# A vision tower with routed experts: turned expert tiles, split contractions in the second attention, squares added before they are summed, and patch weights in four pieces

### Which function is being tuned?

```python
D = 192                                   # 64 images of 3x96x96, 36 tokens each
h = tok(x)                                # shifted 16x16 patches: layernorm over 3840, times gamma, @ W, + b
h = h + attn0(layernorm(h))               # 12 heads of 16, one selection per image
# ffn0: 8 experts, top 2, each token through two of them
for e in range(E):                        # w1: (8, 192, 768), w2: (8, 768, 192)
    h_e = gelu(x @ w1[e] + b1[e], approximate=False)
    out = out + (h_e @ w2[e] + b2[e]) * we[..., e:e + 1]
# attn1: 12 heads of 64
qkv = einsum('bpv,havn->bhapn', x, w_qkv) # contraction over 192
# ffn1: 16 experts, top 4, and a shared one
```

### Which lines change?

The expert tiles are turned: the product with w1 makes the hidden values with the hidden index on the partitions, so that the activation (now six, each with its bias as a column) leaves them ready for the second product, and the six transposes and the copy behind them are gone. The 192 inputs are split as 128 and 64, and the 64 rows are held twice, on the lower and the upper half of the partitions. An expert's part of w1 is copied to a fixed place ahead of its tile. The second attention's products split their contraction in the same way. The squares of a patch pair are added up from eight blocks to two by VectorE before the product with the counts; the features are laid out so that one count column serves all blocks. The patch weights come in four pieces, each waited for by itself.

```diff
         def _(sp):
             sp.dma_start(ident[:, :], ident_c).then_inc(s_const, 16)
-            for t, d in ((arena1[0:KP, 0:A_W], tok_w), (tg[0:KP, :, :], tok_g), (tbe[0:KP, :, :], tok_be),
-                         (tb_row[0:1, :], tok_b), (cnt[0:KP, :, :], tok_cnt)):
+            for t, d in ((tg[0:KP, :, :], tok_g), (tbe[0:KP, :, :], tok_be), (tb_row[0:1, :], tok_b), (cnt[0:KP, :, :], tok_cnt)):
                 sp.dma_start(t, d).then_inc(s_tokw, 16)
+            for c in range(KB // 2):
+                sp.dma_start(arena1[0:KP, c * 2 * NS * D:(c + 1) * 2 * NS * D], tok_w[:, c * 2 * NS * D:(c + 1) * 2 * NS * D]
+                             ).then_inc(s_tw[c], 16)
 
             def load_patches(g):
                 sp.dma_start(xp[g % XB][0:KP, :, :].rearrange("p k r -> p (k r)"), x[g, :, :]).then_inc(s_x[g % XB], 16)
 
-            for g in range(XB):
-                load_patches(g)
+            load_patches(0)
+            load_patches(1)
             for t, d in ((wqkv_t[0:HW, :, :], wqkv), (wqkv_t[HW:HW + 1, 1, :], bqkv), (wo_t[0:HW, :, :], wo),
                          (wo_t[HW:HW + 1, 1, :], bo), (selw_t[0:HW, :, :], sel_w),
                          (selb_t[0:R, :], sel_b), (temp_t[0:R, :], temp), (cmask[0:R, :], cmask_c),
                          (later[0:R, :], later_c), (earlier[0:R, :], earlier_c), (rtab[0:R, :], rtab_c),
                          (hmask[0:HW, :], hmask_c)):
                 sp.dma_start(t, d).then_inc(s_w0, 16)
...
+            for t, d in ((w1qkv, wqkv1), (wqkh, wqkh1), (wvh, wvh1), (wo1_t[:, :, :], wo1), (bmask[0:R, :], bmask_c)):
                 sp.dma_start(t, d).then_inc(s_w4, 16)
...
@@ -797,7 +821,19 @@
                 if r == NP - 1:
                     dispatch0(u, 1)
 
+            def expert_weights0(t):
+                e = pool.value_load(etab0[t:t + 1, 0:1], min_val=0, max_val=E0 - 1)
+                if t >= 2:
+                    pool.wait_ge(s_hp, t - 1)
+                pool.tensor_copy(w1s[t % 2], w1_t[:, bass.ds(e * F0, F0)]).then_inc(s_w1s, 1)
+
+            pool.wait_ge(s_tab0, TAB0)
+            pool.wait_ge(s_w1, 16 * (E0 + 2))
+            expert_weights0(0)
+            expert_weights0(1)
             for t in range(NT):
+                if t + 2 < NT:
+                    expert_weights0(t + 2)
                 pool.wait_ge(s_dst0, t + 1)
                 pool.wait_ge(s_yt0, t + 1)
                 pool.indirect_dma_start(rows_y0, bass.IndirectOffsetOnAxis(dst0[t % 4][:, :], 0),
...
             def gelu(t):
                 act.wait_ge(s_hp, t + 1)
-                if t:
-                    act.wait_ge(s_hTp, t)
-                act.activation(hg[:, :].rearrange("p (b f) -> p b f", b=2), ps[:, 1:3, 0:F0 // 2], ACT.Gelu).then_inc(s_hg, 1)
+                act.wait_ge(s_b1c, t + 1)
+                if t >= 2:
+                    act.wait_ge(s_yp, t - 1)
+                for m in range(FB0):
+                    act.activation(hT0[t % 2][:, m, :], bank[1 + 2 * (t % 2) + m % 2][:, m // 2 * TS:(m // 2 + 1) * TS], ACT.Gelu,
+                                   bias=b1c[t % 2][:, m:m + 1]).then_inc(s_hg, 1)
...
             def queries1(p):
-                for n in range(3):
-                    act.wait_ge(s_qkp, 6 * p + n + 1)
+                for c, n in enumerate((0, 2, 1)):
+                    act.wait_ge(s_qkp, 6 * p + c + 1)
                     act.activation(qT[p % 2][:, 2 * n:2 * n + 2, :], bank[4 + n][:, 0:2 * PH].rearrange("p (m r) -> p m r", m=2),
                                    ACT.Copy, scale=float(D1) ** -0.5).then_inc(s_qc, 1)
 
             def keys1(p):
-                for n in range(3):
-                    act.wait_ge(s_qkp, 6 * p + n + 4)
+                for c, n in enumerate((0, 2, 1)):
+                    act.wait_ge(s_qkp, 6 * p + c + 4)
...
         def _(dve):
 
-            dve.wait_ge(s_tokw, 5 * 16)
-            for k in range(KB):
-                dve.tensor_scalar(weff[0:KP, k, 0:D], tw[0:KP, k, 0, :], tg[0:KP, k, 0:1], None,
-                                  ALU.mult).then_inc(s_weff, 1)
-            for j in range(1, NS):
-                for k in range(KB):
-                    dve.wait_ge(s_weff, KB * (j - 1) + k + 1)
-                    dve.scalar_tensor_tensor(weff[0:KP, k, 0:D], tw[0:KP, k, j, :], tg[0:KP, k, j:j + 1],
-                                             weff[0:KP, k, 0:D], ALU.mult, ALU.add).then_inc(s_weff, 1)
+            dve.wait_ge(s_tokw, 4 * 16)
+            for c in range(KB // 2):
+                dve.wait_ge(s_tw[c], 16)
+                for k in (2 * c, 2 * c + 1):
+                    dve.tensor_scalar(weff[0:KP, k, 0:D], tw[0:KP, k, 0, :], tg[0:KP, k, 0:1], None,
+                                      ALU.mult).then_inc(s_weff, 1)
+                for j in range(1, NS):
+                    for k in (2 * c, 2 * c + 1):
+                        dve.wait_ge(s_weff, 2 * NS * c + 2 * (j - 1) + k % 2 + 1)
+                        dve.scalar_tensor_tensor(weff[0:KP, k, 0:D], tw[0:KP, k, j, :], tg[0:KP, k, j:j + 1],
...
+            def half_sums0(e):
+                n = 2 * e % XB
+                dve.wait_ge(s_xsq, 2 * e + 2)
+                dve.tensor_tensor(xsqs[0:KP, n:n + 2, 0:KB // 2 * R], xsqs[0:KP, n:n + 2, 0:KB // 2 * R],
+                                  xsqs[0:KP, n:n + 2, KB // 2 * R:KB * R], ALU.add).then_inc(s_fold, 1)
+
+            def quarter_sums0(e):
+                n = 2 * e % XB
+                dve.wait_ge(s_fold, 2 * e + 1)
+                dve.tensor_tensor(xsqs[0:KP, n:n + 2, 0:KB // 4 * R], xsqs[0:KP, n:n + 2, 0:KB // 4 * R],
+                                  xsqs[0:KP, n:n + 2, KB // 4 * R:KB // 2 * R], ALU.add).then_inc(s_fold, 1)
 
...
+                if e + 1 < NP:
+                    half_sums0(e + 1)
                 if e < NP:
                     embedded0(e)
+                if e + 1 < NP:
+                    quarter_sums0(e + 1)
...
                 dve.wait_ge(s_tTp, t + 1)
                 if t >= 2:
                     dve.wait_ge(s_hp, t - 1)
-                dve.tensor_copy(xt0[t % 2][0:HW, :, :], bank[0][0:HW, 0:2 * TS].rearrange("p (k r) -> p k r", k=2)).then_inc(s_tT, 1)
-
-            def tile_hidden0(t):
-                dve.wait_ge(s_hTp, t + 1)
-                if t:
-                    dve.wait_ge(s_yp, t)
-                dve.tensor_copy(hTt.rearrange("p (b m) r -> p b (m r)", b=2), ps[:, 3:5, 0:3 * TS]).then_inc(s_hT, 1)
-
-            def tile_out0(t):
+                dve.tensor_copy(xt0[t % 2].rearrange("p k r -> p (k r)"), bank[(0, 7)[t % 2]][:, 0:2 * TS]).then_inc(s_tT, 1)
+
+            def tile_expert0(t):
                 e = dve.value_load(etab0[t:t + 1, 0:1], min_val=0, max_val=E0 - 1)
+                if t >= 2:
+                    dve.wait_ge(s_hg, FB0 * (t - 1))
+                dve.tensor_copy(b1c[t % 2][:, :], b1_t[:, bass.ds(e * FB0, FB0)]).then_inc(s_b1c, 1)
+                if t >= 2:
+                    dve.wait_ge(s_hp, t - 1)
+                dve.tensor_copy(w1hs[t % 2], w1h_t[:, bass.ds(e * (F0 // 2), F0 // 2)]).then_inc(s_w1hs, 1)
                 dve.wait_ge(s_xi0[t % NX0], 16 * (t // NX0 + 1))
+                if t >= 4:
+                    dve.wait_ge(s_yt0, t - 3)
+                dve.tensor_copy(gt0[t % 4][:, :], xin0[t % NX0][:, bass.ds(e + DX, 1)]).then_inc(s_gt0, 1)
+                if t >= 4:
+                    dve.wait_ge(s_ys0[t % 4], 16 * (t // 4))
+                dve.tensor_copy(dst0[t % 4][:, :], xin0[t % NX0][:, bass.ds(e + (DX + E0), 1)]).then_inc(s_dst0, 1)
+                return e
+
+            def tile_out0(t, e):
                 if t >= 2:
                     dve.wait_ge(s_yt0, t - 1)
-                dve.tensor_copy(gt0[t % 2][:, :], xin0[t % NX0][:, bass.ds(e + D, 1)]).then_inc(s_gt0, 1)
-                if t >= 4:
-                    dve.wait_ge(s_ys0[t % 4], 16 * (t // 4))
-                dve.tensor_copy(dst0[t % 4][:, :], xin0[t % NX0][:, bass.ds(e + (D + E0), 1)]).then_inc(s_dst0, 1)
-                dve.wait_ge(s_gt0, t + 1)
                 dve.wait_ge(s_yp, t + 1)
-                dve.tensor_tensor(yb0[t % 2][:, :], bank[5][:, 0:D], b2_t[:, bass.ds(e * D, D)], ALU.add).then_inc(s_yb0, 1)
-
+                dve.tensor_tensor(yb0[t % 2][:, :], bank[5 + t % 2][:, 0:D], b2_t[:, bass.ds(e * D, D)], ALU.add).then_inc(s_yb0, 1)
+
...
+                    dve.tensor_scalar(xn[s][0:R, 0:D], h[0:R, 2 * p + s, :], mvh[p % 2][0:R, s, 0:1], rsh[p % 2][0:R, s:s + 1],
+                                      ALU.subtract, ALU.mult)
+                    dve.tensor_scalar(xn[s][0:R, D:2 * KA], h[0:R, 2 * p + s, KA:D], mvh[p % 2][0:R, s, 0:1],
+                                      rsh[p % 2][0:R, s:s + 1], ALU.subtract, ALU.mult).then_inc(s_xn1, 1)
...
         def _(pe):
 
-            pe.wait_ge(s_tokw, 5 * 16)
+            pe.wait_ge(s_tokw, 4 * 16)
             pe.wait_ge(s_c0, 1)
             pe.matmul(bank[6][0:1, 0:D], ones[0:1, 0:1], tb_row[0:1, :], start=True, stop=False)
```

(247 more changed lines are left out.)

79 lines of the change are left out of this document (41 added, 38 removed).

### What does the profiler show before the change?

How to read it: one execution, slowest core, us unless ns; L and a number is a source line. 1 busy time by engine, 2 the same in 40 slices (tenths; PEclk the granted TensorE clock), 3 DMA queues, 4 the chain that set the end, 5 groups by cost and what they waited for, 6 DMA issues and landing times.

```text
span 1203.3 us, 22951 instructions
## 1 busy us (share of the span) xinstructions
PE 1053.0 (88%) x6733; PEld 894.9 (74%) x6733; DVE 586.2 (49%) x2014; ACT 387.0 (32%) x1303; POOL 497.9 (41%) x829
## 2 busy tenths in 40 slices
PE   5899999998659999999389999999996453999995
PEld 2889998997438777777378888888885443888885
DVE  4244546455323333333445666776554122666658
ACT  1122332232102222222135565555553010444420
POOL 1113545554521111111232235777767564566630
PEclk9878988897569999999789999999998565999998
DMA  6131223207411111111200000420002014545546
GB/s 227 49 98 50 65 71 110 70 18 179 124 57 42 36 42 38 38 39 38 75 23 12 12 12 25 120 82 27 27 31 76 26 40 122 141 137 140 137 142 194
DMA packets 50352, 90.06 MB, mean 75 GB/s; under 512 B 12665, under 2 KB 36549, under 8 KB 49818
## 3 DMA queue, kind: packets, MB, share of 16 engines
q1 hardware_dynamic: 37368, 62.34, 18.2%
q0 software_dynamic: 12480, 24.91, 6.4%
q10 hardware_dynamic: 384, 1.34, 0.4%
HBM read 61.90 MB, written 32.01 MB: 78 GB/s over the span
## 4 chain that ended last, share of the span: by engine, by line
PE 72%; POOL 10%; DVE 6%; issue 5%; DMA 3%; ACT 2%; SPq 1%; DVEq 0%; POOLq 0%; ACTq 0%
PE ps L2084 9%; PE ps L2103 7%; PE ps L1873 7%; PE ps L2140 6%; PE ps L2343 5%; POOL rows_x L914 4%; PE ps L2358 4%; PE ps L2148 3%; PE ps L1878 3%; PE ps L2095 2%; PE ps L2183 2%; PE ps L2158 2%; POOL arena L921 2%; PE ps L2332 2%; PE ps L1989 2%
## 5 line engine op out<-in xcount | busy, mean ns | idle before, releaser
L803 POOL DMA_INDIRECT rows_y<-arena,dst x43 | 41.6, 968 | 205.8 <-ACT arena L1095 201.6
L2084 PE MATMUL ps<-arena 96*128 (+1 forms) x344 | 120.2, 492 | 0.0
L960 POOL DMA_INDIRECT rows_y<-arena,dst x87 | 84.2, 968 | 64.3 <-issue 42.0
L1135 ACT ACTIVATE arena<-arena,nmx 108x108 f32<-108x108 f32 x264 | 97.4, 372 | 9.5 <-DVE nmx L1672 9.5
L914 POOL DMA_INDIRECT rows_x<-arena,pos x88 | 88.9, 1011 | 27.6 <-issue 22.7
L2103 PE MATMUL ps<-arena 128*128 x516 | 91.0, 326 | 1.8 <-DVE arena L1526 1.8
L1513 DVE COPY arena<-ps 128x768 f32<-128x768 f32 x43 | 41.1, 957 | 99.2 <-PE ps L2095 99.2
L2084 PEld LDWEIGHTS ps<-arena 96*128 96x128 f32 (+1 forms) x344 | 62.8, 193 | 35.6 <-issue 1.8
L1873 PE MATMUL ps<-arena 126*108 126x193 f32 x352 | 85.0, 404 | 3.2 <-issue 1.8
L2103 PEld LDWEIGHTS ps<-arena 128*128 128x128 f32 x516 | 82.8, 190 | 2.3 <-issue 2.1
L1873 PEld LDWEIGHTS ps<-arena 126*108 126x108 f32 x352 | 73.4, 220 | 8.7 <-issue 6.4
(11 more groups left out here) (288 smaller groups left out, 2319.4 us busy)
## 6 DMA issues: line engine op xcount, KB each, us to landing
arena<-rows_x SPq DMA_DIRECT2D x87, 112.0 KB, 2.0
arena<-in_x SPq DMA_DIRECT2D x22, 425.2 KB
arena<-in_w SPq DMA_DIRECT2D x16, 576.0 KB, 6.1
arena<-rows_y SPq DMA_DIRECT2D x21, 324.0 KB
arena<-rows_x SPq DMA_DIRECT2D x43, 104.0 KB, 1.9
arena<-in_tok_w SPq DMA_DIRECT2D x1, 3780.0 KB
yl<-rows_y SPq DMA_DIRECT2D x21, 162.0 KB
rows_x<-in_pad_c SPq DMA_DIRECT2D x24, 112.0 KB
```

Of the source, the lines that this page charges most:

```text
L960: pool.indirect_dma_start(rows_y1, bass.IndirectOffsetOnAxis(dst1[t % NO][:, :], 0), yt1[t % NO][:, :], None).then_inc(s_ys[t % NO], 16)
L1135: ex = act.activation(p1[g % 2][0:R, head_at(n), :], sm[0:R, n, :], ACT.Exp, bias=nmx[g % 2][0:R, n:n + 1], accum_out=den[g % 2][0:R, head ...
L2084: mm = pe.matmul(bank[1 + b][:, 0:F0 // 2], xt0[t % 2][0:HW + k, k, :], w1_t[0:HW + k, :, :, :].rearrange("p e k f -> p (e k f)") [:, bass ...
```

### How long did it take before?

| what | us |
|---|---|
| median of 3 runs | 1197.28 |
| the profiled execution | 1205.07 |
| its span in the trace | 1203.3 |
| TensorE busy in the span | 1053.0 (88%) |
| VectorE, ScalarE, GpSimd busy | 586.2, 387.0, 497.9 |
| mean granted TensorE clock | 0.897 |

### What did the forecast say?

TensorE was taken to bound the kernel everywhere but the head. Gains of 12 (head) + 20 (squares) + 45 (tiles) + 26 (second attention) = 103 off 1197, minus some 8 for clock and filling, gave 1102 us, range 1070 to 1142.

### Faster or slower?

The kernel now needs 5.8% less time.

The changed kernel took 1127.98 us, the median of 4 runs (1124.94 to 1138.65). The kernel before took 1197.74 us, the median of 4 runs too (1196.38 to 1205.22). The ratio is 0.942, with a 95% interval of 0.935 to 0.950: 70 us less. The two profiled executions lie further apart, 1123.9 against 1203.3 us of span, since that of before was among its slowest runs and that of the changed kernel among its fastest.

The account below looks back on a forecast made before the run.

Parts of the forecast that it names:

- a lower clock: Whole kernel: some 8 us of the 103 us of gains lost to lower clock and filling of the stages.
- the turned expert tiles: Expert tiles: transposes go, first product gets cheaper; about 1.1 us off the 5.42 us period, 45 us over 43 tiles.
- The squares: Embedding and first attention: a quarter of the squares' records stays, 2.4 us less for 11 pairs, 26 us, 20 kept.
- The second attention, the step that failed: Second attention: shorter queries, keys and values save 3.5 us for each of 11 pairs, 38 us, of which 26 kept.
- A quarter goes: Second attention, per pair: a quarter of 48 query and key records, 2.2 us, and of 16 value records, 1.3 us.
- the softmax chain: Second attention: this chain will show through, so only 26 of the 38 us are kept.
- The head: Head: products on patch-weight pieces run while the rest lands, so the first embedding comes some 12 us earlier.
- the way to slower: Expert tiles: GpSimd's weight copy and scatter, with VectorE's copy, exceed the tile; 6.2 us a tile, 1215 us; slower 0.03.

### Why was the prediction right, and where its sum was off?

The forecast was 1102 us, with 1070 to 1142 as its range; 1128 was measured. The change is faster by 5.8%, and the range held it. The sum had 103 us of gains less 8 for a lower clock. A stage's length times its mean granted clock is about its length at full speed, and by this measure the gains were 79 us, and some 10 of them were lost to the clock, whose mean went from 0.90 to 0.887. Of the 26 us between forecast and result, 13 lie in the second attention, 5 in the expert tiles, 3.5 in the head, and 1 or 2 each in the squares, the passage from the first attention to the tiles, and the clock.

**The main cause: the turned expert tiles.** With the rest of the change undone or made as costly as before, the kernel took 1161.8 us beside 1204.1 for the kernel before, 42 of 70 us. The tile stage takes 216.8 to 217.1 us instead of 255.4 in every trace of the tile as changed. The step was right: TensorE is never idle in a tile, so what leaves it leaves the time, and the six transposes and a quarter of the first product leave it. The period of a tile went from 5.42 to 4.57 us, 0.85 less where 1.1 was forecast, and the stage got 38 us shorter where 45 were. The term left out was the passage between full-height products (contracting over 128 partitions) and half-height ones (over 64): about 0.1 us on each side of each, 0.39 a tile. With the short products made in full height the tile took 4.85 us, which is 0.67 more for the lost pairing less this 0.39. The Trainium skill, TensorEngine Tiling (Array Packing), section Tiling Modes, states that changing the tiling mode drains TensorE. The trace agrees in that each change costs time, 0.39 us for the two in a tile.

**The squares.** Forecast: three quarters of 32 records a pair go, 26 us, and 20 are kept because the stretch has waits. The stage got 22 us shorter, and 17.4 longer again with the additions alone undone; by length times clock it is 19 to 21. The step held, and so did the discount.

**The second attention, the step that failed.** "A quarter goes" of queries, keys and values was to give 3.5 us a pair (two groups of 108 tokens), 38 us in all, of which 26 were kept. A pair lost 1.7 us (14.00 to 13.15 us a group), and the stage 12 us in one trace and 6 in another, 13 by length times clock. It was also read as bounded by TensorE for 99% of the time, which is a stretch of 100 us in its middle; over the whole stage TensorE was busy 321.7 of 340.6 us, 94%. Two things were off.

The first is the count. Only four of the six short products of queries or keys alternate between halves, two stand in one half at full price, and each passage costs about as in the tiles. So those products gained 0.44 us a group and not 1.1, and the values 0.36 and not 0.65. The Trainium skill, TensorEngine Tiling (Array Packing), Restrictions and Gotchas, states that different row tiles cannot access the same PSUM bank at once; the two unpaired products do write one bank, and no run here paired them.

The second is a wait and the clock behind it. GpSimd's four scatters stand in front of a small addition of the router; VectorE waits for that addition, and its copy for the attention stands behind it. VectorE waited as long in the kernel before (34.9 us against 35.4), but TensorE, now earlier at each step, waits behind it for 11.0 us instead of 5.6. After such a wait of 2.2 us the clock was at 1.2 GHz for 10.2 us. Making the short products of this stage in full height added 17 us by span times clock (1017 against 1000), but cost no time that can be told (1130.5 us, ratio 0.941 against 0.942), as the mean clock was 0.901 instead of 0.887. Putting the addition ahead of the scatters took the kernel to 1106.2 us, beside 1131.2 for the changed kernel, and the stage from 334.2 to 313.8. The forecast had a cut for "the softmax chain"; the chain that counted was the router's.

**The head.** Forecast 12 us earlier, measured 8.5. The products start with the first piece at 8.5 us instead of 15.7, and then TensorE's own 80 records and the column sums fill the time to 27.2, so the gain is the earlier start and the gaps that fell away. That the loads still had to land was allowed for, that TensorE's work after the first piece bounds the head was not.

**What was not forecast.** The passage from the first attention to the tiles grew from 25.4 to 27.5 us, at half clock. GpSimd writes 64 more columns for each row there, 1.12 us in its chain; the other 1 us lies between the end of its last scatter and the first tile (6.0 us instead of 5.0), and what causes it is not shown. GpSimd's busy time there also holds the first two weight copies, 1.60 us, behind the last scatter. And the way to slower, GpSimd's weight copy filling the tile, was far: the copy takes 0.83 and the scatter 0.98 of 4.57 us. Its price was wrong besides: 34 us on top of 1197, with the other gains lost, are 1231 us and not 1215.

### What carries over to other kernels?

Before a product is cut to half height, write down its records in pairs that really alternate, and charge about 0.1 us at each side of each passage between full and half height: here a tile kept 0.28 of 0.67 us. A gain in a stage that TensorE bounds lasts only if the other engines' programs keep up in order: look for a long instruction ahead of a short one that a faster engine will ask for. Look there also when the kernel before shows the wait but does not suffer from it. When two runs differ by 10 us, compare the stages by length times granted clock before looking for a cause.
